# GpSimd's early work in an axial-attention kernel is placed behind VectorE's subtraction or product

### Which function is being tuned?

```python
ax, ay = jnp.split(x, 2, axis=1)
ax = _mha(ax, xq_w, ..., rel_x)                        # 4 heads of 128, rows of 56
ay = _mha(ay.transpose(0, 1, 3, 2), yq_w, ..., rel_y).transpose(0, 1, 3, 2)
net = _conv1x1(cp_w, cp_b, jnp.concatenate([ax, ay], axis=1))
net = net * ls1[None] + x
h = jax.nn.gelu(_conv1x1(m1_w, m1_b, net), approximate=False)
out = _conv1x1(m2_w, m2_b, h)
return out * ls2[None] + net
# inside _mha, for every row or column:
att = softmax(q k^T * HD ** (-0.5) + bias[rel])
out = proj(att v) + x
```

### What does the change do?

GpSimd's program alone changes, but for one number in a wait of ScalarE. In phases 0 to 4 the low parts of rows_lo and of the next columns wait for the product of the phase's second step. The scaling, the high and the low parts of the MLP's weights stand in six places of phases 1, 2 and 3, each behind a subtraction of the maximum. The order of the three weights is m1, cp, m2; m1 isn't scaled.

```diff
@@ ScalarE, before phase 3
-                    act.wait_ge(mlp_lo_prep, 3)
+                    act.wait_ge(mlp_lo_prep, 2)
@@ GpSimd
             def scale_mlp(n):
-                pool.wait_ge(mlp_in, 16 * 5)
...
-            parts = ((st_cp, cp_hi, cp_lo), (st_m1, m1_hi, m1_lo), (st_m2, m2_hi, m2_lo))
-
-            def split_mlp(n):
+            parts = ((st_m1, m1_hi, m1_lo), (st_cp, cp_hi, cp_lo), (st_m2, m2_hi, m2_lo))
+
+            def mlp_high(n):
                 w, hi, lo = parts[n]
-                pool.wait_ge(mlp_scaled, 2)
+                pool.wait_ge(mlp_scaled, n)
                 nc.gpsimd.tensor_copy(hi[:, :, :], w).then_inc(mlp_hi_prep, 1)
+
+            def mlp_low(n):
+                w, hi, lo = parts[n]
                 pool.wait_ge(mlp_hi_prep, n + 1)
                 nc.gpsimd.tensor_tensor(lo[:, :, :], w, hi[:, :, :].bitcast(F32),
                                         ALU.subtract).then_inc(mlp_lo_prep, 1)
+
+            def prepare(q, hs):
+
+                if 1 <= q <= 3:
+                    pool.wait_ge(shifted, 2 * q + hs + 2)
+                if q == 1 and hs == 0:
+                    pool.wait_ge(mlp_in, 16 * 5)
+                    scale_mlp(0)
+                    mlp_high(0)
+                if q == 1 and hs == 1:
+                    scale_mlp(1)
+                if q == 2 and hs == 0:
+                    mlp_low(0)
+                if q == 2 and hs == 1:
+                    mlp_high(1)
+                    mlp_low(1)
+                if q == 3 and hs == 0:
+                    mlp_high(2)
+                if q == 3 and hs == 1:
+                    mlp_low(2)
...
             def phase(q, later, after, c=None):
                 if c is not None and known(c):
                     split_net(c - 1, net[:, :, :], mo[:, 0:2], mo[:, 2:4])
+                if c is None:
+                    prepare(q, 0)
                 if later:
                     columns_lo(q + 1, 1)
...
-                if isinstance(q, int) and q == 1:
-                    scale_mlp(0)
-                    scale_mlp(1)
-                if isinstance(q, int) and q == 2:
-                    for n in range(3):
-                        split_mlp(n)
+                if c is None:
+                    prepare(q, 1)
+                    pool.wait_ge(prob_made, 2 * q + 3)
```

### What does the profiler show before the change?

The page is one execution under the profiler, slowest core; times in us unless marked ns, Lnnn a source line. Parts: engine busy times, 40 slices in busy tenths (PEclk is TensorE's granted clock), DMA queues, the critical chain, the costliest instruction groups (busy, mean ns, idle before and its releaser), DMA issues.

```text
span 1772.2 us, 51766 instructions
## 1 busy us (share of the span) xinstructions
PE 1747.7 (99%) x17328; PEld 1612.9 (91%) x17328; DVE 1547.2 (87%) x2558; ACT 1217.9 (69%) x2396; POOL 713.6 (40%) x568
## 2 busy tenths in 40 slices
PE   8999999999999999999999999999999999999999
PEld 7778999999999999999999999999999999999888
DVE  7999888888888888888888888888888988888975
ACT  6767777676767777676767767676767777676732
POOL 2423434444343434444343434434343434434343
PEclk9999999999999999999999999999999999999999
DMA  5111121212111121212112121212112121212111
GB/s 149 38 43 48 58 69 52 73 47 73 48 60 62 57 67 52 73 47 75 44 56 67 57 67 51 74 47 69 50 57 67 55 70 47 78 47 66 56 63 42
DMA packets 62336, 107.23 MB, mean 61 GB/s; under 512 B 8528, under 2 KB 42320, under 8 KB 62288
## 3 DMA queue, kind: packets, MB, share of 16 engines
q1 hardware_dynamic: 62144, 106.56, 19.3%
q10 hardware_dynamic: 144, 0.02, 0.0%
HBM read 80.86 MB, written 25.69 MB: 60 GB/s over the span
## 4 chain that ended last, share of the span: by engine, by line
PE 92%; DVE 6%; issue 1%; ACT 0%; POOL 0%; DVEq 0%; POOLq 0%; ACTq 0%
PE ps_mlp L388 12%; PE ps_mlp L390 12%; PE ps_mlp L389 12%; PE ps_s L447 11%; PE ps_z L510 10%; PE ps_z L480 9%; PE ps_s L388 6%; PE ps_z L462 5%; PE ps_z L512 5%; PE ps_s L390 5%; PE ps_s L389 5%; DVE z_parts L996 1%; DVE score L958 1%; DVE score L949 1%; DVE row_max L954 1%
## 5 line engine op out<-in xcount | busy, mean ns | idle before, releaser
L1186 POOL TENSOR_TENSOR x_lo<-xs,x_hi 128x448 fp32r<-128x448 f32 x112 | 134.4, 1200 | 486.6 <-DVE x_hi L943 477.1
L755 ACT ACTIVATE z_parts<-ps_z 128x448 fp32r<-128x448 f32 x448 | 207.5, 550 | 137.2 <-PE ps_z L480 135.1
L719 ACT ACTIVATE u<-ps_s,u_bias 128x448 f32<-128x448 f32 x442 | 268.9, 651 | 22.6 <-PE ps_s L390 22.6
L996 DVE TENSOR_TENSOR z_parts<-ps_z,z_parts 128x448 fp32r<-128x448 f32 x448 | 247.6, 615 | 0.0
L1191 POOL TENSOR_TENSOR xt_lo<-xt,xt_hi 128x512 fp32r<-128x512 f32 x112 | 186.0, 1662 | 145.8 <-ACT xt_hi L731 145.8
L510 PE MATMUL ps_z<-z_parts,o_hi 128*128 128x448 f32 x896 | 220.7, 368 | 5.6 <-DVE z_parts L996 5.6
L447 PEld LDWEIGHTS ps_s<-xs,u 128*56 128x56 f32 x7168 | 194.3, 132 | 18.2 <-issue 17.1
L447 PE MATMUL ps_s<-xs,u 128*56 128x56 f32 x7168 | 208.9, 216 | 0.7 <-ACT u L719 0.7
L779 ACT ACTIVATE ay<-ps_z,o_bias 128x112 f32 (+1 forms) x232 | 93.6, 470 | 139.5 <-PE ps_z L512 138.1
L510 PEld LDWEIGHTS ps_z<-z_parts,o_hi 128*128 128x128 f32 x896 | 167.2, 188 | 22.4 <-issue 9.1
L800 ACT ACTIVATE hid<-ps_mlp,cols 128x448 f32<-128x448 f32 x212 | 133.6, 631 | 71.3 <-PE ps_mlp L390 71.3
(11 more groups left out here) (161 smaller groups left out, 4619.1 us busy)
## 6 DMA issues: line engine op xcount, KB each, us to landing
xs<-xseq SPq DMA_DIRECT2D x112, 224.0 KB, 2.7
xt<-xtok SPq DMA_DIRECT2D x224, 112.0 KB
out<-net SPq DMA_DIRECT2D x106, 224.0 KB, 2.0
x_tail<-xtail SPq DMA_DIRECT2D x52, 448.0 KB, 3.5
out<-u SPq DMA_DIRECT2D x6, 224.0 KB, 1.9
xs<-xtail SPq DMA_DIRECT2D x2, 448.0 KB, 3.5
xt<-xtail SPq DMA_DIRECT2D x2, 448.0 KB, 3.8
ay<-wq SPq DMA_DIRECT2D x2, 256.0 KB, 4.0
```

The costliest lines, as they stand in the source:

```text
L719: nc.scalar.activation(u[:, :, h, :], bank[:, 0:BLK].rearrange("p (s i) -> p s i", i=L), ACT.Identity, bias=u_bias[:, br, h:h + 1]).then_i ...
L755: nc.scalar.activation(weighed(z_hi, buf, 2 * hs + kk, sq), weighed_ps(kk, sq), ACT.Copy).then_inc(made, 1)
L996: nc.vector.tensor_tensor(weighed(z_lo, buf, 2 * hs + kk, sq), weighed_ps(kk, sq), weighed(z_hi, buf, 2 * hs + kk, sq).bitcast(F32), ALU.s ...
```

### What were the times without the change?

| what | value |
|---|---|
| time, median of 3 | 1774.22 us |
| the profiled execution: its own time, its span | 1774.05 us, 1772.2 us |
| busy over the span: TensorE, VectorE, ScalarE, GpSimd | 99%, 87%, 69%, 40% |
| busy in 100 to 120 us: TensorE, VectorE | 18.12, 18.28 of 20 us |
| busy in 180 to 200 us: TensorE, VectorE | 20.00, 17.92 of 20 us |
| granted TensorE clock in 80 to 100 us, and in the stretches of 20 us on both sides | 0.91, and 1.00 |

### Did it help?

The kernel needs nearly the same time, 0.27% less.

| | before | with the change |
|---|---|---|
| time, median (13 runs each) | 1775.70 us (1773.50 to 1777.26) | 1770.88 us (1769.10 to 1773.21) |
| the profiled execution: time, span | 1774.05, 1772.2 us | 1770.96, 1768.8 us |
| first bias addition (step 0) | 14.00 us | 15.68 us |
| bias addition of step 2 to that of step 11 | 104.54 us | 99.39 us |
| from the bias addition of step 11 to the end | 1632.75 us | 1632.84 us |

The ratio of the times is 0.9973, 95% interval 0.9965 to 0.9981: faster by 4.8 us. The profiled executions differ by less, 3.4 us of span, since the one after started 1.68 us later; the stretch that the change acts on became 5.15 us shorter.

A forecast was written before the change was run, and what follows sets the result against it. In the first 140 us the chain through VectorE's softmax, with TensorE's transposes and scores between, was taken as the bound. Phases 0 to 4 save 0.6, 1.2, 3.7, 0.6 and 0.6 us, together 6.7 us, giving 1767.6 us, range 1765.5 to 1770.5 us.

The forecast's parts named there:

- The cause: First 140 us: VectorE's subtraction and product run long over GpSimd's two-input SBUF operations, up to 3.12 us instead of 1.09.
- The gain carries on to the end: From about 150 us TensorE is busy throughout, so the early chain's gain moves the whole rest forward and is kept.
- The size: Phases 0 to 4: bias-addition distances fall to 10.81 us undisturbed, about 10.95 with an o_lo, together 6.7 us.
- new waits from GpSimd's later low parts: Rows' low parts end about 1.4 us after the product, TensorE wants them 2.9 us after it; nothing joins the chain.
- The phase 2 term: Phase 2: 3.7 us saved, the lowered clock included; if that stays, some 0.5 us stay too.
- The way to slower: Later low parts delay tile reload or weighing 2 us in each of five phases: 10 us, 1777.5 us; slower 0.02.

### Why was the prediction right and where it was wrong?

**The cause was right.** (A step is one softmax, and two steps make a phase.) In the kernel before, operations of VectorE with two SBUF inputs (the subtraction of the maximum, the product with the reciprocal) and operations of GpSimd on SBUF kept each other waiting: a subtraction that began 0.22 us after a 2.39 us operation of GpSimd took 3.12 us in place of 1.09. The change placed GpSimd's work between them, all of these became 1.09 us, and the stretch in which the change acts, from the bias addition of step 2 to that of step 11, fell from 104.54 to 99.39 us. This is the main cause of the 4.8 us. It is the place and not the amount of the work: with the same pieces started at the row maximum instead of after the subtraction, subtractions of 2.25 us came back and the kernel took 1774.2 us. Of the change's two parts, the wait for the product alone gave 1771.2 us, and the spreading of the weights alone 1771.5 us, against 1775.6 us before and 1770.9 us for both. That looks as if either part were nearly the whole, but these medians mix runs of different clocks. The stretch tells them apart, 101.04, 100.51 and 99.39 us, and so do the runs with a mean granted clock of 1.000: 1770.5 to 1771.3, 1769.8 to 1770.1 and 1769.1 to 1769.8 us. Either part alone also kept the clock from falling in the traced phase 2, so that this gain counts in both.

The Trainium skill, SBUF — State Buffer, section Who interferes with whom, says that the two engines share a pair of ports as an exclusive lock, which whoever comes first has for the whole instruction, that VectorE needs it for the second of two SBUF inputs, and that its operations with one SBUF input or fewer, outside its 2-port modes, don't contend. The traces agree: the row maximum (one input) and z_parts (one input in PSUM) kept 1.09 and 2.21 us under GpSimd's operations; and where the product began 0.12 us ahead of GpSimd's low part it kept 1.09 us, and the low part took 2.12 us in place of 1.3.

**The gain carries on to the end.** That TensorE is busy throughout after about 150 us, and just moves forward, held: from step 11 to the end it was 1632.75 us before and 1632.84 us after. The collisions themselves go on there in both kernels: over the 100 products behind 150 us the mean is 1.33 us before and 1.32 us after, and they cost nothing that shows, as TensorE is busy throughout.

**The size was wrong, 6.7 us against 4.8.** The prediction took off all that a second step had above its undisturbed length. The step that failed is that each second step would fall to 10.81 us (10.95 with a low part of the output weight) and that nothing new would join the chain. The slowed product of phases 0, 3 and 4 was 0.6 us too long, but only 0.4 us of that was on the path, as TensorE had its own work to do before the transposes. With the change TensorE's projections ended last before the transposes, and the second steps of phases 0, 1, 3 and 4 took 11.05, 11.02, 11.02 and 11.09 us. With 8 matmuls of the projections left out in each of them, and nothing else touched, they took 10.82, 10.82, 10.81 and 10.87 us. In phase 2, which also has the output bias's 8 matmuls (0.79 us), it is 11.72 us against 10.84 us without those of the projections. By phase the terms were 0.6, 1.2, 3.7, 0.6 and 0.6 us, and measured were 0.37, 1.09, 2.93, 0.39 and 0.38 us: 5.15 us in all. The prediction looked for new waits from GpSimd's later low parts, and there were none; it didn't ask how close the second-latest chain was, which cost it 1.55 us, though in phase 2 of the kernel before the chain already ran through the projections and not the product (75.05 to 77.57 us and 87.92 to 91.75 us).

**The phase 2 term held two things.** In the kernel before TensorE waited 1.22 us for VectorE there, and then its clock fell to the level of 1.2 GHz: this step took 14.65 us, its projections and transposes 5.17 us. With the wait for the product alone the step had the same long subtraction at full clock: it took 13.04 us, its projections and transposes 3.58 us. With the whole change it took 11.72 us. Taken off in this order, 1.61 us went with the clock and 1.32 us with the held subtraction, whose 2.03 us too many were partly hidden behind TensorE's work; of the 5.15 us in all, 3.54 were then waits of the two engines for each other. But the order matters, since the product of this step was held as well in the kernel before:

```profile
89.09 2.10 DVE L979 TENSOR_TENSOR prob<-expd,row_rec 120x896 f32<-120x896 f32 x1
```

It ended at 91.19 us, and the slow projections, which ended at 91.75 us, hid it. They began at 87.92 us; at full clock, where they took 2.76 us with the wait alone, they would have ended at 90.68 us and the product would have been the last, by 0.5 us. The transposes right behind a held product also took 1.04 us in place of 0.82 in phase 0. By this estimate the clock alone cost 0.8 to 1.1 us in phase 2, and the engines' waits for each other 4.1 to 4.3 us of the 5.15. The prediction had the clock's fall at 0.5 us, too little either way.

**The time it started from was low.** The forecast of 1767.6 us took the 1774.22 us of three runs; 13 runs gave 1775.70 us. From there the same sum gives 1769.0 us, within the stated range of 1765.5 to 1770.5 us; measured was 1770.88 us, just above it. The range allowed neither for this nor for the clock's part in a median: of 27 runs of the kernel before, 3 with a mean granted clock of 1.000 took 1773.2 to 1773.3 us, 8 with 0.999 took 1773.9 to 1774.4, 7 with 0.998 took 1775.3 to 1776.6, and 9 with less took 1776.7 to 1777.9. The changed kernel's five runs at 1.000 took 1769.1 to 1769.8 us. Compared at 1.000, the gain is about 4.0 us (4.2 us of the span), near the 4.1 to 4.3 us of waits just estimated. At 1.000 there is no room for the fall in phase 2, as the traced executions with it had 0.999; but no execution of the kernel before at 1.000 was traced, so this remains worked out and not shown.

**The way to slower did not come.** The prediction's strongest rival had the later low parts hold up the weighing of the values or the reload of the tiles. They were ready in time: xt_lo ended at 45.81 us in phase 0, and TensorE came to the weighing at 47.57 us.

### What carries over to other kernels?

Where one instruction has two durations in a trace, look what the other engine ran in that instant; here an operation of VectorE with two SBUF inputs beside one of GpSimd on SBUF was enough, and a wait that places the helper's work in a gap was worth 3.3 us against the same work started one operation earlier. Before you book a shortened operation in full, find the chain that ends second at the same join: here TensorE's projections were only 0.4 us behind the slowed product, and more than a third of what the product lost (0.23 of 0.6 us) wasn't to be had. And for effects of a few us in 1775, read the traces' distances between fixed points, and the granted clock of every run, before the median.

### What did the runs show that was not expected?

The clock's fall isn't a plain function of the wait ahead of it. Behind a wait of 1.22 us in phase 2 it fell in both traces of the kernel before; behind a wait of 1.19 us at the same instructions, with the wait for the product alone added, it stayed at 1.00. With the pieces started at the row maximum it fell behind a wait of 1.93 us in step 8. What decides it stays open.

At the start of an execution the clock was down to 0.61 in 8 to 12 us in the traced run with the change, and 1.00 in the one before, over the same instructions; the first nine matmuls of 448 columns then came 0.37 us apart in place of 0.21, and the whole launch was 1.68 us later. The first bias addition of eight traces came at 13.94 to 17.80 us. It came at 13.94 to 14.10 us in the four in which TensorE had waited 0.56 to 0.93 us before its first matmul of 448 columns, and at 15.42 to 17.80 us in the four in which it had waited 1.00 to 2.16 us there; that the wait is the cause isn't shown. The Trainium skill, TensorE: Matmul & The Clock Gate, section What's actually happening, says that the clock's monitor isn't tied to the kernel's start, so that the same kernel warms up differently from run to run. Two executions of the changed kernel agree: the same eight matmuls at 5.1 us took 1.25 us in one and 1.79 us in the other.
